# Transposes by pairs between quarter pieces of the up product, a second buffer for layer 0's transposed rows, ranking pieces moved

## The edit

- `norm_a`, `norm_c` and `turn_q` become stages of one pair of tiles each, and the list may put other work between the pairs.
- `up` is cut into four pieces per half group in place of two; the pairs of `norm_a` stand between pieces of `up`, those of `turn_q` between pieces of `down`, and the third pair of `norm_c` behind the last `down` product.
- In layer 0 the transposed rows (XS) get two buffers; `support` of a group moves behind the transposes of the next group, and `nrm_0` moves ahead of `kmax`. ScalarE does the scaled copy first and the plain copy second.
- The ranking pieces stand ahead of `kmax` (two) and ahead of `acc` (one), no longer three at the end of each group; the one between the first two `calc_0` is gone. Their number stays 13.
- Two scratch rows of `placed` move to another buffer, so a wait of ScalarE on `e_listed` goes; VectorE's wait for the columns moves from its start to `gs`.

```diff
-PE_US = {"norm_a": 1.1, "norm_c": 1.1, "keys": 4.3, "queries": 1.7, "ctx": 5.4, "turn_q": 1.1, "attend": 1.7}
+PE_US = {"norm_a": 0.4, "norm_c": 0.4, "keys": 4.3, "queries": 1.7, "ctx": 5.4, "turn_q": 0.4, "attend": 1.7}
...
+def woven(*rows):
+    out = []
+    for n in range(max(len(r) for r in rows)):
+        for r in rows:
+            out += r[n:n + 1]
+    return out
...
 def front():
...
-    s += [("calc_0", 0), ("nrm_0", 0), ("x_write", 0)] + rank(1) + [("calc_0", 1), ("nrm_0", 1), ("x_write", 1)]
+    s += [("calc_0", 0), ("nrm_0", 0), ("x_write", 0), ("calc_0", 1), ("nrm_0", 1), ("x_write", 1)]
     for g in range(NG):
-        s += [("norm_a", 0, g), ("keys", 0, g)]
+        s += normed_a(0, g)
+        if g:
+            s += [("support", g - 1)]
+        s += [("keys", 0, g)]
         if g + 2 < NG:
             s += [("calc_0", g + 2)]
         if g:
             s += [("ctx", 0, g - 1)]
-        s += [("kmax", 0, g), ("kexp", 0, g)]
-        if g:
-            s += [("acc", 0, g - 1)]
-        s += [("support", g)]
         if g + 2 < NG:
             s += [("nrm_0", g + 2), ("x_write", g + 2)]
-        s += rank(3 if g < NG - 1 else 0)
+        s += rank(2 if g else 1) + [("kmax", 0, g), ("kexp", 0, g)]
+        if g:
+            s += rank(1) + [("acc", 0, g - 1)]
         if g == 2:
             s += queries(0, 0) + softened(0, 0)
         if g == 3:
-            s += [("turn_q", 0, 0)]
-    s += [("placed",)] + queries(0, 1, [0]) + ...
+            s += turned_q(0, 0)
+    s += [("support", NG - 1), ("placed",)] + queries(0, 1, [0]) + ...
...
 def turn(l, g):
...
-    s += up(l, g, 0, 0) + up(l, g, 0, 1)
+    s += ups(l, g, 0, 0, 3)
     if more:
-        s += [("norm_a", n, a), ("keys", n, a)]
+        s += woven(normed_a(n, a), ups(l, g, 0, 3) + ups(l, g, 1, 0, 2)) + [("keys", n, a)]
         if not last:
             s += queries(n, a)
-    s += up(l, g, 1, 0) + up(l, g, 1, 1)
+        s += ups(l, g, 1, 2)
+    else:
+        s += ups(l, g, 0, 3) + ups(l, g, 1)
...
-    s += [("down", l, g, 0, 0), ("down", l, g, 0, 1), ("sum", l, g, 0)]
+    s += [("down", l, g, 0, 0)]
+    if more and not last:
+        s += turned_q(n, a)[:1]
+    s += [("down", l, g, 0, 1)]
+    if more and not last:
+        s += turned_q(n, a)[1:2]
+    s += [("sum", l, g, 0)]
...
     if not last:
-        s += [("norm_c", l, g + 2), ("bias", l, g + 2)]
-    elif more:
-        s += [("norm_a", n, NG - 1)]
-    s += [("down", l, g, 1, 0), ("sum", l, g, 1)]
+        s += normed_c(l, g + 2)[:2] + [("down", l, g, 1, 0)] + normed_c(l, g + 2)[2:] + [("bias", l, g + 2)]
+    else:
+        s += (normed_a(n, NG - 1) if more else []) + [("down", l, g, 1, 0)]
+    s += [("sum", l, g, 1)]
...
-        XS = KX[1]
+        XS = [KX[1], KX[0]]
...
             # ScalarE, norm_a
-                    if l == 0:
-                        act.activation(XS[:, :, off * T:(off + part) * T], bank, ACT.Copy)
-                    affine(QT, slice((first + off) * T, (first + off + part) * T), bank, l, LN1_G, LN1_B)
+                affine(QT, slice((first + off) * T, (first + off + part) * T), bank, l, LN1_G, LN1_B, l > 0)
+                if l == 0:
+                    act.activation(XS[a % 2][:, :, off * T:(off + part) * T], bank, ACT.Copy).then_inc(sem["t_done"], 1)
```

More of the change, by code:

```diff
@@ L54 @@
 C_BATCHES = [HALF[0], HALF[1]] + [(g * G, G) for g in range(1, NG)]
-LAST_ROWS = [(b, len(pairs(C_BATCHES[b][1])) - 1) for b in range(1, NG + 1)]
+LAST_PAIR = [len(pairs(tiles)) - 1 for _, tiles in C_BATCHES]
+LAST_ROWS = [(b, LAST_PAIR[b]) for b in range(1, NG + 1)]
 RANKS = NB // 2
+UPS = 4
 def halves(tiles):
@@ L81, in counts @@
         "calc_a": lambda: {"xa_ready": tiles},
-        "norm_a": lambda: {"t_ready": len(pairs(tiles)), "t_done": len(pairs(tiles))},
+        "norm_a": lambda: {"t_ready": 1, "t_done": 1},
         "support": lambda: {"wide_ready": NP, "wide_done": NP, "sup_stored": 16},
@@ L92, in counts @@
         "soften": lambda: {"qn_ready": 1},
-        "turn_q": lambda: {"t_ready": NP, "t_done": NP},
+        "turn_q": lambda: {"t_ready": 1, "t_done": 1},
         "gn": lambda: {"gn_ready": 1}, "gt": lambda: {"gt_ready": 1}, "gs": lambda: {"gs_ready": 1},
@@ L99, in counts @@
         "calc_c": lambda: {"xc_ready": tiles},
-        "norm_c": lambda: {"t_ready": len(pairs(tiles)), "t_done": len(pairs(tiles))},
-        "up": lambda: {"wide_ready": FB // 2, "wide_done": FB // 2},
+        "norm_c": lambda: {"t_ready": 1, "t_done": 1},
+        "up": lambda: {"wide_ready": FB // UPS, "wide_done": FB // UPS},
         "down": lambda: {"row_ready": 1},
@@ L117, in counts @@
     return table[name]() if name in table else {}
-PE_US = {"norm_a": 1.1, "norm_c": 1.1, "keys": 4.3, "queries": 1.7, "ctx": 5.4, "turn_q": 1.1, "attend": 1.7}
+PE_US = {"norm_a": 0.4, "norm_c": 0.4, "keys": 4.3, "queries": 1.7, "ctx": 5.4, "turn_q": 0.4, "attend": 1.7}
 def pe_us(key):
     if key[0] == "up":
-        return 5.2 if key[3] == 0 else 3.5
+        return 2.6 if key[3] == 0 else 1.7
     if key[0] == "down":
@@ L163, in softened, with normed_a, normed_c, turned_q @@
     return [("qexp", l, g), ("soften", l, g)]
+def normed_a(l, a):
+    return [("norm_a", l, a, n) for n in range(len(pairs(batches(l)[a][1])))]
+def normed_c(l, b):
+    return [("norm_c", l, b, n) for n in range(LAST_PAIR[b] + 1)]
+def turned_q(l, g):
+    return [("turn_q", l, g, n) for n in range(NP)]
+def ups(l, g, h, first=0, end=UPS):
+    return [("up", l, g, h, part) for part in range(first, end)]
+def woven(*rows):
[4 more added lines that the diff above has]
+    return out
 def front():
@@ L189, in front @@
         if g == 3:
-            s += [("turn_q", 0, 0)]
-    s += [("placed",)] + queries(0, 1, [0]) + [("ctx", 0, NG - 1), ("acc", 0, NG - 1), ("gn", 0)] + queries(0, 1, [1])
+            s += turned_q(0, 0)
+    s += [("support", NG - 1), ("placed",)] + queries(0, 1, [0]) + [("ctx", 0, NG - 1), ("acc", 0, NG - 1), ("gn", 0)]
+    s += queries(0, 1, [1])
     s += [("gt", 0), ("gs", 0)] + queries(0, 1, [2]) + [("cm", 0), ("mask", 0), ("mm", 0), ("ms", 0)]
@@ L199, in head @@
     return attended(l, 0) + [("calc_c", l, 0)] + attends(l, 1) + [("EDGES",)] + joins(l, 1) + (
-        [("soften", 0, 1)] if l == 0 else []) + [("calc_c", l, 1), ("norm_c", l, 0), ("bias", l, 0)]
-def up(l, g, h, part):
-    return [("up", l, g, h, part)]
+        [("soften", 0, 1)] if l == 0 else []) + [("calc_c", l, 1)] + normed_c(l, 0) + [("bias", l, 0)]
 def first_turn(l):
-    s = up(l, 0, 0, 0) + [("norm_c", l, 1), ("bias", l, 1)]
+    s = ups(l, 0, 0, 0, 1) + normed_c(l, 1) + [("bias", l, 1)]
     if l == 0:
-        s += [("turn_q", 0, 1)] + queries(0, 2) + softened(0, 2)
-        s += up(l, 0, 0, 1) + queries(0, 3) + softened(0, 3) + up(l, 0, 1, 0) + [("turn_q", 0, 2)]
-        s += queries(0, 4) + softened(0, 4) + up(l, 0, 1, 1) + [("turn_q", 0, 3)]
+        s += turned_q(0, 1)[:1] + queries(0, 2) + softened(0, 2) + ups(l, 0, 0, 1, 2) + turned_q(0, 1)[1:2]
+        s += ups(l, 0, 0, 2, 3) + turned_q(0, 1)[2:] + queries(0, 3) + softened(0, 3)
+        s += woven(ups(l, 0, 0, 3) + ups(l, 0, 1, 0, 2), turned_q(0, 2))
+        s += queries(0, 4) + softened(0, 4) + woven(ups(l, 0, 1, 2), turned_q(0, 3))
         s += [("load_q", 1), ("load_k", 1)]
     else:
-        s += up(l, 0, 0, 1) + [("soften", l, 3)] + up(l, 0, 1, 0) + [("soften", l, 4)] + [("turn_q", l, 3)] + up(l, 0, 1, 1)
-    s += attended(l, 2) + [("calc_c", l, 2), ("down", l, 0, 0, 0), ("turn_q", l, 4), ("down", l, 0, 0, 1),
-          ("sum", l, 0, 0), ("norm_c", l, 2), ("bias", l, 2), ("down", l, 0, 1, 0), ("sum", l, 0, 1)]
+        s += [("soften", l, 3)] + ups(l, 0, 0, 1) + [("soften", l, 4)] + woven(ups(l, 0, 1), turned_q(l, 3))
+    s += attended(l, 2) + [("calc_c", l, 2)] + woven([("down", l, 0, 0, 0), ("down", l, 0, 0, 1)], turned_q(l, 4))
+    s += [("sum", l, 0, 0)] + normed_c(l, 2)[:2] + [("down", l, 0, 1, 0)] + normed_c(l, 2)[2:] + [("bias", l, 2), ("sum", l, 0, 1)]
     return s
@@ L245, in turn @@
         s += [("load_1", n)]
-    s += [("down", l, g, 0, 0), ("down", l, g, 0, 1), ("sum", l, g, 0)]
+    s += [("down", l, g, 0, 0)]
[5 more added lines that the diff above has]
+    s += [("sum", l, g, 0)]
     if more and last:
         s += [("calc_a", n, NG - 1)]
-    if more and not last:
-        s += [("turn_q", n, a)]
     if more:
         s += [("ctx", n, a), ("acc", n, a)]
+    if more and not last:
+        s += turned_q(n, a)[2:]
     if not last:
-        s += [("norm_c", l, g + 2), ("bias", l, g + 2)]
-    elif more:
-        s += [("norm_a", n, NG - 1)]
-    s += [("down", l, g, 1, 0), ("sum", l, g, 1)]
+        s += normed_c(l, g + 2)[:2] + [("down", l, g, 1, 0)] + normed_c(l, g + 2)[2:] + [("bias", l, g + 2)]
+    else:
+        s += (normed_a(n, NG - 1) if more else []) + [("down", l, g, 1, 0)]
+    s += [("sum", l, g, 1)]
     if last and more:
@@ L263, in boundary @@
 def boundary(n):
```

(113 more changed lines are left out.)

## What the kernel has to compute

```python
def gnn(x, W, edge_row, edge_col, edge_val):
    support = jnp.matmul(x, W)
    msgs = support[edge_col] * edge_val[:, None]
    return jax.ops.segment_sum(msgs, edge_row, num_segments=3125)

def linear_attn(x, Wq, Wk, Wv, Wo, bo):          # 8 heads of 32
    q = softmax(split(x @ Wq) * scale, axis=-1)
    k = softmax(split(x @ Wk) * scale, axis=-2)  # over all rows
    v = split(x @ Wv)
    context = einsum('bhnd,bhne->bhde', k, v)
    return einsum('bhnd,bhde->bhne', q, context) @ Wo + bo

def mix(x, ...):
    for i in range(4):
        x = x + linear_attn(layernorm(x, ln1_g[i], ln1_b[i]), ...)
        h = layernorm(x, ln2_g[i], ln2_b[i])
        x = x + (gelu(h @ W1[i] + b1[i]) @ W2[i] + b2[i])   # 256 -> 1024 -> 256
    return x

xn = layernorm(x)
x = x + gnn(xn, gnn_W, src, dst, edge_weight) + mix(xn, ...)
x = x + ffn(layernorm(x), ...)
```

## The kernel as it stood

| | |
|---|---|
| median of 3 runs | 1878.51 us (1877.95 to 1879.28) |
| profiled execution: time, span | 1875.06 us, 1873.1 us |
| TensorE matmul (PE) | 86% busy, 6918 instructions |
| VectorE (DVE) | 56% |
| ScalarE (ACT) | 32% |
| GpSimd (POOL) | 51% |
| mean granted TensorE clock | 0.954 |
| chain that ended last, by engine | PE 40%, POOL 26%, DVE 15%, issue 12%, ACT 5% |
| largest line of that chain | the scatter of edge records (L728), 21% |

### Its profile

One profiled execution on the slowest core, in us unless ns is written; L12 is line 12 of the kernel. 1 busy time (PEld: TensorE's weight loads), 2 busy tenths in 40 slices (PEclk: granted clock), 3 DMA queues, 4 the chain that ended last, 5 costly groups with the idle time before them and its releaser, 6 DMA issues.

```text
span 1873.1 us, 22054 instructions
## 1 busy us (share of the span) xinstructions
PE 1616.8 (86%) x6918; PEld 1226.9 (66%) x6918; DVE 1044.2 (56%) x3032; ACT 594.3 (32%) x1480; POOL 956.7 (51%) x950
## 2 busy tenths in 40 slices
PE   3877899999889999788899999988899899677878
PEld 2655677777767777575767777766777777433366
DVE  6855554452553454357667666657654654576632
ACT  3542523434234334322132232312212111055511
POOL 4106987777777777513454544542555555223200
PEclk9878999999989999999999999999999999799969
DMA  5000000000100000222222222221222222400001
GB/s 179 32 24 28 12 2 2 2 2 24 38 18 2 3 2 2 70 71 66 67 76 62 68 65 68 93 91 51 74 80 74 72 81 75 56 0 1 1 12 57
DMA packets 49608, 84.58 MB, mean 45 GB/s; under 512 B 20806, under 2 KB 33750, under 8 KB 48406
## 3 DMA queue, kind: packets, MB, share of 16 engines
q0 software_dynamic: 32656, 56.25, 11.0%
q1 hardware_dynamic: 16838, 26.94, 4.4%
HBM read 75.06 MB, written 8.07 MB: 44 GB/s over the span
## 4 chain that ended last, share of the span: by engine, by line
PE 40%; POOL 26%; DVE 15%; issue 12%; ACT 5%; DVEq 1%; DMA 1%; SPq 0%; ACTq 0%; POOLq 0%
POOL edge_records L728 21%; PE P L940 9%; PE P L969 7%; PE P L956 7%; DVE AGG L1501 3%; PE P L846 3%; PE P L876 3%; POOL HOT L701 3%; PE P L1119 2%; PE P L820 2%; POOL REC L707 2%; ACT UT L1255 2%; ACT big L1135 1%; DVE ST L1303 1%; PE P L1020 1%
## 5 line engine op out<-in xcount | busy, mean ns | idle before, releaser
L744 POOL DMA_INDIRECT MSG<-support_rows,REC x416 | 401.8, 966 | 437.7 <-PE P L969 329.5
L728 POOL DMA_INDIRECT edge_records<-REC x392 | 392.3, 1001 | 122.4 <-issue 122.1
L956 PE MATMUL P<-W,UT 128*125 128x256 f32 x1600 | 360.2, 383 | 16.7 <-DVE X L1380 16.3
L940 PE MATMUL P<-big,W 128*128 128x250 f32 (+1 forms) x1280 | 354.3, 432 | 13.6 <-ACT UT L1232 7.4
L956 PEld LDWEIGHTS P<-W,UT 128*125 128x125 f32 x1600 | 301.1, 190 | 67.3 <-issue 22.7
L1501 DVE TENSOR_TENSOR AGG<-P,AGG 125x256 f32 x416 | 176.3, 424 | 287.0 <-PE P L969 231.9
L940 PEld LDWEIGHTS P<-big,W 128*128 128x128 f32 x1280 | 238.1, 191 | 113.3 <-issue 11.9
L1232 ACT ACTIVATE UT<-P,COLS 128x375 f32<-128x375 f32 (+1 forms) x320 | 166.7, 522 | 396.8 <-PE P L940 396.7
L969 PE MATMUL P<-MSG,HOT 128*125 128x256 f32 x832 | 208.5, 392 | 28.5 <-DVE AGG L1501 16.6
L969 PEld LDWEIGHTS P<-MSG,HOT 128*125 128x125 f32 x832 | 157.1, 192 | 67.6 <-DVE HOT L1474 18.5
L1135 ACT ACTIVATE big<-P,COLS 128x250 f32<-128x250 f32 (+1 forms) x240 | 106.2, 529 | 208.1 <-PE P L795 208.1
(11 more groups left out here) (229 smaller groups left out, 1956.2 us busy)
## 6 DMA issues: line engine op xcount, KB each, us to landing
W<-in_w SPq DMA_DIRECT2D x8, 1024.0 KB, 5.9
MSG<-support_rows,REC POOLq DMA_INDIRECT x416
edge_records<-REC POOLq DMA_INDIRECT x392
AGG<-in_x SPq DMA_DIRECT2D x5, 625.0 KB
support_rows<-MSG SPq DMA_DIRECT2D x5, 625.0 KB
out<-X SPq DMA_DIRECT2D x5, 625.0 KB
WQK<-in_w_qk SPq DMA_DIRECT2D x8, 256.0 KB, 3.9
WVO<-in_w_vo SPq DMA_DIRECT2D x4, 512.0 KB, 3.5
```

The lines of the kernel that those rows point to most:

```text
L728: pool.indirect_dma_start(rec_d, bass.IndirectOffsetOnAxis(ap=REC0[:, e, 3:4].bitcast(I32), axis=0), REC0[:, e, :], None).then_inc(sent[i] ...
L744: pool.indirect_dma_start(MSG[:, n % UNIT, :], None, sup_d, bass.IndirectOffsetOnAxis(ap=REC3[:, n, 0:1].bitcast(I32), axis=0)).then_inc(s ...
L940: mm = pe.matmul(WIDE[n % 2][:, 0:tiles * T], W1[:, k, j * 128:(j + 1) * 128], KX[g % 2][:, k, off * T:(off + tiles) * T], start=(k == 0), ...
L956: mm = pe.matmul(row_bank(r)[0:T, i * D:(i + 1) * D], UT[h][:, j, at], W2[:, j, :], start=(j == 0), stop=(j == FB - 1))
```

## Timing with the edit

About level: a run takes 0.45% more time than it did.

The changed kernel takes 1886.72 us (median of 6 runs, 1884.47 to 1887.51), the kernel before in the same runs 1878.89 us (1874.12 to 1880.01). The ratio is 1.0045, with a 95% interval of 1.0034 to 1.0056: slower by about 8 us.

What follows compares the result with a forecast made beforehand. GpSimd was taken to bound the kernel until the first edge product at 774 us, TensorE from there to the end. The sum was 1878.5 - 16 (front) - 11 (waits behind it) = 1851.5 us; predicted 1851 us, range 1834 to 1868.

Steps and rivals of the forecast that it cites:

- The two stretches: Until 774 us GpSimd sets the pace and TensorE's savings become idle time; behind it TensorE sets the end.
- The front, 16 us: Up to the first edge product: placing starts near 137 us, and that product comes 16 us earlier.
- The term for the three ranking pieces, 11.0 us: Ahead of the queries' maximum: ranking pieces move ahead of the keys' maximum, into VectorE's waiting time, saving 11.0 us.
- 2.6 us for the norming behind the support product: Before the placing: ScalarE's norming leaves the chain with the support product, which must still be made; 2.6 us counted.
- 2.4 us for the same in other groups: Before the placing: the same alternation of support product and norming in the other groups, about 2.4 us.
- From the first edge product to the end, 11 us gained: Behind the first edge product: TensorE sets the end, every wait taken from it counts, 11 us saved.
- two thirds of 17.7 us of waits on transposes and keys: Behind the first edge product: transposes wait 10.3 us, keys' product 7.4 us; weaving recovers about two thirds, 11 us.
- the danger for the softened queries: In the woven turns: softened queries are wanted before the second down product, a reason to count only 11 us.
- pairs that wait for VectorE: In the woven turns: some pairs will wait for VectorE, a reason to count only 11 us.
- The way to the other side, about 1888 us: Two ranking pieces ahead of each keys' maximum delay the placing some 10 us; weaving gives nothing back; slower had chance 0.10.

Runs made afterwards that it cites:

- The front by itself: Kernel before with only the change's ranking pieces, support, two row buffers and smaller waits, turns and edge sets in the old order: 1869.93 us, ratio 0.995.

## Afterwards

### Why the prediction was wrong

**The main cause.** The change moved the sets of edge products, the filler work between the stages of a turn. They are given out by the stages' costs, and with finer stages and other costs two sets in each of layer 2's turns 1 to 3 came to stand between a row product (queries, down) and the VectorE step that empties its PSUM bank (maximum, residual sum). VectorE's four edge additions, with the four comparisons between them, take about 2.8 us; that step waits for them, the next product waits for its bank (2.08 us at the queries, 1.35 us at the context), and behind five of these six waits TensorE's granted clock was between 0.53 and 0.69 over the next 3 us. The three turns went from 241.2 to 257.0 us. Put behind the maximum and the sum, with the weaving (the pairs of transposes between the pieces of up and down) kept, they took 237.6 us; and moving two sets a turn in that way in the kernel before, with nothing woven, made them 256.8 us and that kernel 1890.7 us. With the sets also kept from following quarter pieces the whole change takes 1858.97 us: the sets' places, with the sum listed ahead of one pair of transposes, cost 1886.72 - 1858.97 = 27.8 us, while with the sets so placed the change gains 18.7 us on the kernel before (1877.67 us in the same runs).

**The two stretches: right.** The prediction said that GpSimd sets the time up to the first edge product, and that what TensorE saves ahead of it becomes idle time. That idle time grew from 9.0 to 26.4 us while the product started 12.3 us earlier.

**The front, 16 us: right in kind, too large.** The placing of the edges, with which GpSimd starts once VectorE has closed the ranking, began 9.3 us earlier. The term for the three ranking pieces, 11.0 us, came: the queries' maximum starts 11.3 us earlier. The further terms, 2.6 us for the norming behind the support product and 2.4 us for the same in other groups (this one was counted from no row), did not come: from the maximum to the placing the time grew from 55.2 to 57.2 us. The support product and the norming did not leave the chain; the support product now stands on it ahead of the keys' product, and the one of the third group took 7.03 us at a granted clock of 0.63, against 4.48 us at full clock before. The size hangs on that clock, which the forecast does not count: in one other execution of the same front, where the clock was higher, the placing began at 138.12 us, 15.2 us earlier; in the two further ones that were profiled, at 143.76 and 144.45 us. The front by itself made the kernel 1869.93 us, against 1877.67 us before.

**From the first edge product to the end, 11 us gained: the step that failed.** The prediction held that every wait taken from TensorE there counts, and took two thirds of 17.7 us of waits on transposes and keys. Those waits did go. What it left out is that the diff also changes the costs and the grain by which the edge sets are placed, so that some of a turn's 9 or 10 sets, of four edge additions each, would stand elsewhere in VectorE's order. It named the danger for the softened queries, which brought no such wait, and for pairs that wait for VectorE, which the normed rows did (7.8 us in place of 3.0 us), but not for the steps that free a bank. In place of 11 us gained, layers 2 and 3 lost 23.5 us net (the first turn of layer 2 -5.6, its turns 1 to 3 +15.7, its turn 4 with the boundary +3.9, layer 3 +9.5); with the sets put back behind the two steps and behind halves of up, 4.7 us of loss stayed in layer 3. The size of 11 us fits with the sets placed well: weaving and front together took 1858.97 us, the front alone 1869.93 us, 11.0 us more. That it fits so closely is luck: by the profiled executions 3.6 us of it arose ahead of layer 2, 7.1 us in layer 2's first turn, 3.1 us in its turns 1 to 3 and 2.9 us in its turn 4 with the boundary, and layer 3 lost 5.7 us.

**The way to the other side, about 1888 us: near the time, by another way.** It had the ranking pieces delay the placing by some 10 us; the placing came 9.3 us earlier, and the loss arose in layers 2 and 3. That the time agrees is luck.

The Trainium skill bears on the cause: "PSUM — Partial Sum Buffer", section "Engine vs sequencer instructions", says that VectorE's queue is strict first in, first out. The trace agrees: VectorE stood idle for 4.83 us until 1036.04 us, and in the last 1.2 us or so of it the first queries' product was already done, but the edge additions were next in its order and the maximum came behind them.

### What to carry to other kernels

Where filler work is given out by a cost model, any change to the grain or the costs of the stages moves the filler too; print the merged order before and after, and look at each engine's own part of it. A piece of filler may stand behind a product on TensorE, but on the engine that empties the product's bank it belongs behind the step that empties it: here that order was worth 19.4 us over three turns (257.0 to 237.6 us). A wait taken away in front of a product that waits for something else anyway gives nothing; the traces of layer 3 read so for the third pair of transposes.

### What the runs showed of the hardware that was not expected

A short stand of TensorE can cost more than its length. Granted clock in stretches of the changed kernel (stretch: length, busy us of each engine, granted clock, DMA share, GB/s): right behind the 1.35 us wait (the last of four within 7 us, 3.3 us together), then 4 us later; right behind the 2.08 us wait; and behind the 2.60 us wait of a down product in layer 3:

```profile
1075.10:1079.00 3.90, 3.84 (x13) 3.30 (x14) 0.34 (x2) 0.77 (x2) 1.73 (x2) 0.56 0.35 105
1079.00:1082.20 3.20, 3.16 (x15) 2.46 (x14) 0.00 (x0) 0.38 (x1) 0.00 (x0) 1.00 0.00 0
1040.40:1043.00 2.60, 2.58 (x8) 2.17 (x9) 2.10 (x4) 0.00 (x0) 0.94 (x1) 0.65 0.34 101
...
1402.90:1406.00 3.10, 3.08 (x8) 2.43 (x9) 2.90 (x14) 0.00 (x0) 1.22 (x2) 0.52 0.33 100
```

0.52 and 0.56 are close to the lower of the two levels, 1.2 of 2.4 GHz. The up product behind the queries took 5.04 us behind the wait and 3.54 us without it, so 2.08 us of waiting cost about 3.6 us. Not every such wait does this. The same wait in the third of the three turns (2.09 us, until 1126.82 us) was followed by a granted clock of 1.00 over 3 us. A wait of 2.59 us ahead of the same down product of layer 3 was followed by 0.53 in the changed kernel and by 1.00 in the one with the sets behind half pieces:

```profile
1467.66 8.83 PE L991 MATMUL P<-W,UT 128*125 128x256 f32 x32 [2.59 <-DVE X L1416]
...
1441.86 7.14 PE L993 MATMUL P<-W,UT 128*125 128x256 f32 x32 [2.59 <-DVE X L1418]
```

So the length of a wait does not decide it by itself, and what does is not shown. In the three turns TensorE was busy for 234.1 us at a mean granted clock of 0.97, against 226.0 us at 1.00 before, with the same work: by that, as an estimate, about 8 of the 15.7 us lost there are clock, not waiting.
